# Routing steps placed closer behind attention, a first table made two steps sooner, and the queue that loads rows released by the row numbers alone

### Which function is being tuned?

```python
x = mu                                            # 4 sequences, 1024 tokens, 128 features
# attention: q, k, v; causal scores; only the 8 largest of a row are kept; softmax; local messages added
x = layernorm(x + attention(x))
# feed-forward of 8 experts, 2 for each token
xn = rms_norm(x, norm_scale)
scores = xn @ w_router.T                          # [4096, 8]
scores_topk, idx = top_k(scores, 2)
weights = softmax(scores_topk)
u, gate = split(moe_linear(xn, idx, w_up))        # 2 * 256 wide
down = moe_linear(u * silu(gate), idx, w_down)    # 256 -> 128
out = layernorm(x + sum(down * weights) + x_skip)
```

### Which lines change?

For the first six groups the hops from the second half of the normalisation on stand one or two steps sooner (a dictionary `NEAR` overrides `back`), and some of them stand at another place within their step: the transpose of the normalised rows before the attention's transposes, the router product after them, its copy on ACT after the copies of the probabilities; the two halves of the choice on DVE follow each other directly. The totals, and with them the table, are made two steps sooner (`TOTAL_STEP` 28 becomes 26). SyncE waits for the row numbers (a new semaphore) instead of the end of the table, and reads the first eight in two halves of four. Six filler matmuls of PE ahead of the first beat are taken out. The last two groups keep their steps and places.

```diff
-        TOTAL_STEP = EARLY * G + 8
+        TOTAL_STEP = EARLY * G + 6
...
-            "rank_experts": (10, 36, 41), "names": (11, 36, 41), "choices": (11, 37, 42), "gap": (11, 43, 43), "den": (11, 44, 44),
+            "names": (11, 36, 41), "choices": (11, 37, 42), "gap": (11, 43, 43), "den": (11, 44, 44),
...
+        NEAR = {"normed_b": 7, "turn_xn": 8, "store_xn": 8, "route": 8, "store_route": 8, "names": 9, "choices": 9,
+                "gap": 9, "den": 9, "rank": 9, "store_rank": 9, "weights": 10, "count": 9, "position": 10}
...
-                sooner = 1 if g == EARLY - 1 and back >= 10 else 0
-                if u == (G * g + back - sooner if g < NG - 2 else last_but_one if g == NG - 2 else last):
+                if u == (G * g + NEAR.get(hop, back) if g < NG - 2 else last_but_one if g == NG - 2 else last):
...
@@ SyncE
-            sp.wait_ge(S_taba, 1)
-            for j in range(0, FIRST, OCTET):
+            sp.wait_ge(S_tabr, 1)
+            for j in range(0, OCTET, OCTET // 2):
+                load_rows(j, OCTET // 2)
+            for j in range(OCTET, FIRST, OCTET):
                 load_rows(j, OCTET)
...
@@ TensorE
                 if b == 0:
-                    keep_running(6)
                     pe.wait_ge(S_pr, TILES)
...
                 late_qkv(u)
+                for g in due(u, "turn_xn"):
+                    if g < NG - 2:
+                        turn_xn(g)
                 for g in due(u, "route"):
-                    route(g)
+                    if g >= NG - 2:
+                        route(g)
                 if u == TILES - 1:
                     keep_running(8)
                 if u < TILES:
                     turn_probs(u)
+                for g in due(u, "route"):
+                    if g < NG - 2:
+                        route(g)
...
                 for g in due(u, "turn_xn"):
-                    turn_xn(g)
+                    if g >= NG - 2:
+                        turn_xn(g)
...
@@ ScalarE: for the first six groups
@@ store_xn stands after exps(u + 1), store_route after store_probs(u), normed_b after normed_a
...
@@ VectorE
-                    ve.tensor_copy(rowi[:, now], rowg[:, now])
+                    ve.tensor_copy(rowi[:, now], rowg[:, now]).then_inc(S_tabr, 1)
...
                 for g in due(u, "names"):
-                    if g >= NG - 2:
-                        rank_experts(g)
+                    rank_experts(g)
                     name_experts(g)
...
-                for g in due(u, "rank_experts"):
-                    if g < NG - 2:
-                        rank_experts(g)
```

More of the change, by code:

```diff
@@ L197, in build @@
         S_pi = sem("position_made"); S_ds = sem("dst_written"); S_scat = [sem(f"scattered{i}") for i in range(SLOTS)]; S_nm = sem("scale_and_shift_made"); S_rr = sem("recip_rstd_made"); S_sk = sem("skip_share_made")
-        S_tot = sem("totals_made"); S_tots = sem("totals_stored"); S_tab = sem("table_step"); S_taba = sem("first_tiles_tabled"); S_tabd = sem("tables_done")
+        S_tot = sem("totals_made"); S_tots = sem("totals_stored"); S_tab = sem("table_step"); S_tabr = sem("first_rows_tabled"); S_taba = sem("first_tiles_tabled"); S_tabd = sem("tables_done")
         S_padz = sem("pad_zeroed"); S_padv = sem("pad_made"); S_padw = sem("pad_written"); S_wh = sem("up_rounded"); S_wl = sem("up_rest_made"); S_wrs = sem("router_scaled")
@@ L797, in _ @@
                 for g in due(u, "store_xn"):
-                    store_xn(g)
+                    if g >= NG - 2:
+                        store_xn(g)
                 if u + 1 < TILES:
                     exps(u + 1)
+                for g in due(u, "store_xn"):
+                    if g < NG - 2:
+                        store_xn(g)
                 if u == 11:
@@ L814, in _ @@
                 for g in due(u, "normed_b"):
-                    normed(g, range(G // 2, G))
+                    if g >= NG - 2:
+                        normed(g, range(G // 2, G))
                 for g in due(u, "store_route"):
-                    store_route(g)
+                    if g >= NG - 2:
+                        store_route(g)
                 for g in due(u, "gap"):
@@ L821, in _ @@
                     store_probs(u)
+                for g in due(u, "store_route"):
+                    if g < NG - 2:
+                        store_route(g)
                 for g in due(u, "rstd"):
@@ L825, in _ @@
                     normed(g, range(G // 2))
+                for g in due(u, "normed_b"):
+                    if g < NG - 2:
+                        normed(g, range(G // 2, G))
                 if u == TOTAL_STEP:
```

### Where does the old version spend its time?

The page is one execution under the profiler, slowest core; times in us unless marked ns, Lnnn a source line. Parts: engine busy times, 40 slices in busy tenths (PEclk is TensorE's granted clock), DMA queues, the critical chain, the costliest instruction groups (busy, mean ns, idle before and its releaser), DMA issues.

```text
span 328.3 us, 7264 instructions
## 1 busy us (share of the span) xinstructions
PE 273.4 (83%) x1668; PEld 209.8 (64%) x1668; DVE 248.8 (76%) x957; ACT 205.0 (62%) x556; POOL 180.3 (55%) x175
## 2 busy tenths in 40 slices
PE   7999959989997979797787899989999999993000
PEld 4555645658785757576676777768888888882000
DVE  1477777998876999989983777887777777782395
ACT  2766864668685868685855676546566656652094
POOL 0698860000036557247645655777777777776480
PEclk9999987999999979999997999999999999999555
DMA  7861000000001531001114442113444431110895
GB/s 206 292 212 49 0 1 3 0 0 2 1 16 52 206 119 41 27 17 49 36 33 100 121 121 74 59 54 114 123 116 117 130 87 56 37 52 25 293 316 159
DMA packets 26108, 28.87 MB, mean 88 GB/s; under 512 B 5061, under 2 KB 20679, under 8 KB 25684
## 3 DMA queue, kind: packets, MB, share of 16 engines
q1 hardware_dynamic: 19044, 15.19, 16.2%
q0 software_dynamic: 4880, 10.60, 10.0%
q10 hardware_dynamic: 2144, 2.62, 2.2%
HBM read 17.27 MB, written 11.58 MB: 88 GB/s over the span
## 4 chain that ended last, share of the span: by engine, by line
PE 45%; DVE 18%; issue 14%; POOL 11%; ACT 4%; DMA 4%; SPq 1%; ACTq 0%; DVEq 0%; POOLq 0%
PE PS L569 8%; PE PS L549 6%; POOL spare L1339 6%; PE PS L551 5%; PE PS L550 4%; PE PS L558 4%; PE PS L476 4%; PE PS L448 4%; POOL spare L1343 3%; DVE pr L935 2%; DMA wup<-in_muT 2%; PE PS L539 2%; PE PS L463 2%; DVE st L1275 2%; PE PS L366 1%
## 5 line engine op out<-in xcount | busy, mean ns | idle before, releaser
L1366 POOL DMA_INDIRECT buckets<-rows,posi x64 | 65.6, 1025 | 89.9 <-DVE posi L1045 72.3
L780 ACT ACTIVATE sg<-PS 128x256 f32<-128x256 f32 x71 | 27.3, 385 | 33.9 <-PE PS L551 33.5
L1379 POOL DMA_INDIRECT expert_out<-sil,xg x39 | 38.3, 983 | 18.2 <-issue 9.5
L1151 DVE TENSOR_TENSOR hh<-PS,sg 128x256 f32<-128x256 f32 x71 | 30.1, 424 | 22.1 <-ACT sg L780 21.2
L569 PE MATMUL PS<-wdn,hT 128*128 x284 | 44.2, 278 | 0.7 <-DVE sil L1170 0.6
L476 PE MATMUL PS<-vp,pT 128*128 128x128 f32 x288 | 38.8, 281 | 4.2 <-DVE xres L947 3.5
L448 PE MATMUL PS<-kT,qT 128*128 128x512 f32 (+3 forms) x96 | 39.4, 523 | 1.6 <-issue 1.6
L476 PEld LDWEIGHTS PS<-vp,pT 128*128 128x128 f32 x288 | 35.1, 194 | 6.3 <-issue 5.0
L569 PEld LDWEIGHTS PS<-wdn,hT 128*128 128x128 f32 x284 | 37.2, 191 | 1.7 <-issue 1.3
L1379 POOL DMA_INDIRECT expert_out<-pr,ex x32 | 31.4, 980 | 9.8 <-issue 7.6
L549 PE MATMUL PS<-spare,xgl 128*128 x71 | 35.5, 499 | 0.8 <-DVE hh L1151 0.2
(11 more groups left out here) (177 smaller groups left out, 632.7 us busy)
## 6 DMA issues: line engine op xcount, KB each, us to landing
xg<-buckets SPq DMA_DIRECT2D x39, 65.5 KB, 2.1
ex<-buckets SPq DMA_DIRECT2D x32, 65.5 KB, 1.9
wup<-in_wupT SPq DMA_DIRECT2D x1, 2048.0 KB, 9.7
qT<-expert_out SPq DMA_DIRECT2D x8, 256.0 KB, 6.6
kT<-expert_out ACTq DMA_DIRECT2D x8, 256.0 KB, 7.3
out<-kT SPq DMA_DIRECT2D x8, 256.0 KB, 2.4
wup<-in_muT SPq DMA_DIRECT2D x1, 1024.0 KB, 9.4
xres<-in_mu POOLq DMA_DIRECT2D x2, 512.0 KB, 5.5
```

What stands on the lines that cost most here:

```text
L780: ac(sg[:, j % 2, :], PS[:, 1 + j % 2, HIDDEN:2 * HIDDEN], ACT.Silu).then_inc(S_si, 1)
L1151: tt(hh[:, j % 2, :], PS[:, 1 + j % 2, 0:HIDDEN], sg[:, j % 2, :], ALU.mult).then_inc(S_h, 1)
L1366: gp.indirect_dma_start(buckets, bass.IndirectOffsetOnAxis(ap=posi[:, g % SLOTS, k, t:t + 1], axis=0), rows[:, g % SLOTS, t, k, :], None). ...
L1379: gp.indirect_dma_start(ydram, bass.IndirectOffsetOnAxis(ap=row_of(j)[:, D:D + 1].bitcast(I32), axis=0), out_of(j), None, bounds_check=PAI ...
```

### What were the times without the change?

| | before |
|---|---|
| time, median of 3 | 330.36 us (329.24 to 330.47) |
| the profiled execution's own time | 330.15 us |
| its span in the trace | 328.3 us |
| PE busy | 273.4 us (83%) |
| DVE busy | 248.8 us (76%) |
| ACT busy | 205.0 us (62%) |
| POOL busy | 180.3 us (55%) |
| mean granted clock | 0.94 |

### What was expected?

The prediction took the hand-over from attention to the feed-forward as the bound where the change acts, with later beats bound by PE and unchanged: 330.4 - 2.4 (earlier first beat) - 1.0 (clock) = 327.0 us, range 324.2 to 330.2 us.

### Faster or slower?

Run time went up by 1.3%.

The changed kernel takes 334.5 us against 330.23 us, both medians of four: 1.0131 times the kernel before, with a 95% interval of 1.0102 to 1.0160. One of the four executions of the changed kernel, 340.2 us at a lower mean granted clock, is left out of the ratio. The kernel is slower by 1.3%, and the forecast was 1% faster.

What follows compares the result with a forecast made beforehand.

Steps and rivals of the forecast that it cites:

- 2.4 us from an earlier first beat: Hand-over from attention to feed-forward: rows there near 169 us, first beat starts near 172.7 us, about 2.4 us sooner.
- 1.0 us from the clock: First beats, granted clock 0.72: with no idle stretch before them they regain 1.0 us of 1.7 us possible.
- I allow nothing net: DVE in attention, busy 38.05 of 40 us: stalls from nearer hops and lost table work, taken as no net change.
- the strongest way to the slower side: Choice of experts waits for router scores: 0.9 us DVE stall in six groups, 5.4 us, giving 332.4 us; slower: chance 0.11.
- the two gains: Earlier first beat at the hand-over, 2.4 us, and regained clock in the first beats, 1.0 us; together 3.4 us.
- The first load was to go out some 5 us sooner: SyncE's release moves to about 162 us, the fifth group's last scatter ends near 164.5 us, first rows there near 169 us.

### Why was the prediction wrong?

The forecast was 327.0 us (324.2 to 330.2), the sum of 2.4 us from an earlier first beat and 1.0 us from the clock, with nothing lost in attention. It came to 334.5 us against 330.23 us, a ratio of 1.0131.

**The step that failed is "I allow nothing net": the forecast counted no stall of DVE in attention.** Attention's last product ended at 177.96 us for 172.17 us, 5.8 us later. The main cause is the place of the choice of experts on DVE: it stands in front of the removal of the eight largest, in the step right after the one in which the router scores are made, and waits for them, 7.7 us in five waits where there was one of 1.1 us. With the choice moved behind the masked product of the same step, and nothing else changed, these waits fell to 1.9 us and the ratio to the kernel before from 1.0131 to 0.9971: 1.6%, about 5.3 us (3.1 us between the two profiled executions). It is the wait and not the choice's own work: put one step later, where it waits for nothing, the choice cost the same in front of the removal (1.0118) and behind the masked product (1.0114).

**The stall was named as the strongest way to the slower side, at a chance of 0.11.** It was priced at 0.9 us for each of six groups, 5.4 us, and 332.4 us in the end. The measured waits were five, up to 2.12 us, 7.7 us in all; attention ended 5.8 us later, so as a delay the price was close. That the time came out above even this is due to the two gains, which that sum kept at 3.4 us: 330.2 + 5.8 for attention - 1.7 for the shorter stretch behind it gives 334.3 us. The scores' path could be read from the diff: PE now makes them behind the attention's transposes of a step, ACT stores them behind the copies of the probabilities, and DVE asks for them a few operations into the next step. DVE was busy 38.05 of 40 us there, which left little room to absorb such a wait.

**The first load was to go out some 5 us sooner; it went out at 172.98 us for 173.12 us.** "Two steps sooner" was counted in steps of the kernel before, but the steps themselves had grown: the row numbers came at 169 us, not 162 us, and the fifth group's last scatter ended at 171.44 us, not 164.5 us. The load wasn't even the limit any more, since attention ended 5 us after it went out. With the release, the reads and the filler put back to their old form in the changed kernel the ratio was 1.0132, the same to 0.7%; in its trace the first beat follows attention's last product after 2.60 us for 1.26 us, so this part saved some 1.3 us there. Where attention wasn't held up, with the choice behind the masked product, the last scatter did end at 165.59 us and the first load went out at 167.15 us, near the forecast.

**The gain at the hand-over is there in a kernel whose attention doesn't move.** The release by the row numbers, two reads of four and no filler, alone on the kernel before, gave a first beat 1.8 us sooner (forecast 2.4 us) and a ratio of 0.9889, 3.7 us (forecast for both terms 3.4 us). That the sizes agree so well may be luck: the profiled executions differ by 1.3 us, and the rest of the 3.7 us isn't seen in the traces.

**The clock came back, and brought nothing.** The stretch of the first beats ran at a granted clock of 1.00 for 0.72, all of it back where the forecast took a part, but from the first beat to the end of the span both kernels took 153.2 us; the term of 1.0 us measured 0.0 us. Some of it was there for a while: the first product of a beat on DVE came 4.12 us behind the first beat's start for 4.59 us, 0.5 us less, and by the end of the span that was gone. DVE waits 1.40 us for the first silu, which stands behind a table load of ACT of 1.28 us, in both traces; that wait a faster PE can't shorten.

**What stays open.** The new steps and places on PE and ACT alone, added to the hand-over alone, took the ratio from 0.9889 to 1.0006, some 1.2%; of that the two traces show 1.9 us between step 2 of attention and the first beat, and not which engine loses it. And the choice put one step later had no wait at all and still took 1.0118 in front of the removal and 1.0114 behind the masked product. So the wait explains the difference between the change and its mended form, but to be rid of the wait isn't enough. In these two kernels attention's last steps ran at a clock of 0.59 and 0.70 (168 to 176 us), but that isn't the origin: with the choice behind, the masked product of step 24 was already 3.6 us later than before (143.61 us for 140.05 us), and the clock from 120 to 160 us was 1.00. Nor does a late choice cost by itself: with the hand-over alone it stands as late, at a ratio of 0.9889. Why these two lose was not found.

### What carries over to other kernels?

Where engines run in program order, a hop of a side chain should ask for its input only where that input is long there, or behind the step's operations that the main chain waits for: moved behind the masked product, the same choice cost 1.6% less. Before counting a gain in steps made sooner, find the last producer of each moved consumer's input and its place in the producer's step. And try the parts of such a change apart: here one part alone was worth 1.1%, and the other took it back and more. Last, look at the clock of the first stretch before reading a profiled execution as typical.

### What did the runs show of the hardware?

Filler matmuls can take much longer than planned, just where the clock that they are to hold up is already low. In the kernel with the choice behind the masked product, PE stood still for 2.19 us before 165.63 us, and the granted clock fell to 0.66 in 168 to 176 us. The eight fillers of step 31 (16 matmuls in the trace), which stand in front of the attention's transposes of that step, then took 3.62 us; in the changed kernel, at a clock of 1.00, they took 1.95 us. DVE waited 3.29 us for what came behind them (1.22 us in the changed kernel). With the choice a step later they took 3.49 and 3.76 us. No run leaves them out, so what they cost or save on balance isn't shown. From the timeline of 160 to 180 us of that kernel:

```profile
165.63 1.22 PE L479 MATMUL PS<-vp,pT 128*128 128x128 f32 x8 [2.19 <-DVE xres L969]
...
169.40 3.62 PE L385 MATMUL PS<-ident 128*128 128x128 f32 x16
...
173.92 0.35 DVE L969 SCALAR_TENSOR_TENSOR xres<-PS,rl,xres 128x128 f32<-128x128 f32 x1 [3.29 <-PE PS L479]
```

The Trainium skill, in "TensorE: Matmul & The Clock Gate", section "Part 1: The HAM clock gate", states that the array's clock is set by how busy the engine has been of late, in its words "the default state is throttled, and activity releases the throttle". The trace of this kernel agrees: the low stretch follows the idle one, and the clock is back at 1.00 in 176 to 184 us, behind the fillers. But the length of the last idle stretch doesn't tell whether the clock falls: in the kernel before PE stood still for 1.09 us in front of the first beat and the clock fell, while in the changed kernel PE stood still for 1.36 us before 169.88 us, was busy for 5.13 us of 168 to 176 us, and the clock stayed at 1.00 up to 184 us.

The kernels also spread more than their profiled executions tell: ten executions of the one with the hand-over part and the places on PE and ACT moved ran from 328.0 to 333.3 us on one chip, those above 331 us at a lower mean granted clock (0.926 to 0.940, for 0.947 in the fastest). One source of it shows in the traces: right after the start of attention's loop, from 48 to 54 us, the clock was 1.00 in that fastest execution and 0.53 in the profiled one of the kernel before, and the masked product of step 2 came at 50.93 us for 53.31 us.
